# Squares of q and k in a normed 16-head attention: taken by ScalarE from PSUM instead of by GpSimd from the copies

### What does this kernel compute?

```python
def rmsnorm(x, g, eps=EPS):
    var = jnp.mean(jnp.square(x), axis=-1, keepdims=True)
    return x * jax.lax.rsqrt(var + eps) * g
...
x = x + _L1_xattn_ref(_layernorm(x, axis=-1), ctx_1024, L1_xattn_Wq, L1_xattn_Wk, L1_xattn_Wv, L1_xattn_Wo, L1_xattn_gq, L1_xattn_gk)
```

### What does the change do?

ACT squares each half of k and q straight from its PSUM bank, just ahead of the copy out of the same bank, and signals the semaphore that POOL's squares signalled. The loop of squares on POOL is gone. The copies still release the banks. The causal attention, which has no rmsnorm, emits what it did before.

```diff
@@ scalar
-        def copy(to, k, unit, n, scale=1.0):
+        def copy(to, squares, k, t, unit, n, scale=1.0):
             self.wait_proj(act, k, n)
-            act.activation(to, self.bank(k, unit)[:, :], ACT.Copy, scale=scale).then_inc(self.free_sem(k, unit), 1)
+            if self.normed:
+                act.activation(squares[:, half(t)], self.bank(k, unit)[:, :], ACT.Square).then_inc(self.squares_ready, 1)
+            act.activation(to[:, half(t)], self.bank(k, unit)[:, :], ACT.Copy, scale=scale).then_inc(
+                self.free_sem(k, unit), 1)
...
-                copy(self.k[:, half(0)], k, "k0", 1)
-                copy(self.k[:, half(1)], k, "k1", 2)
+                copy(self.k, self.k_sq, k, 0, "k0", 1)
+                copy(self.k, self.k_sq, k, 1, "k1", 2)
...
-                copy(self.q[:, half(0)], k, "q0", 3, q_scale)
+                copy(self.q, self.q_sq, k, 0, "q0", 3, q_scale)
...
-                copy(self.q[:, half(1)], k, "q1", 4, q_scale)
+                copy(self.q, self.q_sq, k, 1, "q1", 4, q_scale)
@@ gpsimd
-        def squares(h):
-            for name, src, dst in (("k", self.k, self.k_sq), ("q", self.q, self.q_sq)):
-                for t in range(NH):
-                    self.wait_emptied(pool, h, f"{name}{t}")
-                    pool.tensor_tensor(dst[:, half(t)], src[:, half(t)], src[:, half(t)],
-                                       ALU.mult).then_inc(self.squares_ready, 1)
...
-            if self.normed:
-                squares(k)
```

More of the change, by code:

```diff
@@ L669, in __init__ @@
         self.mix = [c.h[:, 0, :], c.h[:, 1, :], tail]
+        self.q_sq = self.k_sq = None
         if self.normed:
```

### What does the profiler show before the change?

How to read it: one execution, slowest core, us unless ns; L and a number is a source line. 1 busy time by engine, 2 the same in 40 slices (tenths; PEclk the granted TensorE clock), 3 DMA queues, 4 the chain that set the end, 5 groups by cost and what they waited for, 6 DMA issues and landing times.

```text
span 1673.2 us, 18714 instructions
## 1 busy us (share of the span) xinstructions
PE 1415.5 (85%) x6664; PEld 1067.7 (64%) x6664; DVE 1026.5 (61%) x1175; ACT 766.6 (46%) x1475; POOL 699.3 (42%) x388
## 2 busy tenths in 40 slices
PE   6776986999999999884786899999999669999765
PEld 4434455867677777543564788888887558887532
DVE  3664367977777777552575398888885543334454
ACT  2104326777777776433222455555554223333343
POOL 1000007876666666021451297555551355555000
PEclk8897897899999999966897699999999779999787
DMA  2000011111121110000220222222211254443000
GB/s 72 1 9 12 0 45 63 63 40 63 37 70 43 60 49 21 17 17 28 83 70 13 76 70 98 73 74 76 75 49 51 45 117 113 110 111 80 1 10 16
DMA packets 34218, 88.70 MB, mean 53 GB/s; under 512 B 4229, under 2 KB 11285, under 8 KB 33799
## 3 DMA queue, kind: packets, MB, share of 16 engines
q1 hardware_dynamic: 34143, 87.70, 17.8%
HBM read 85.12 MB, written 2.56 MB: 52 GB/s over the span
## 4 chain that ended last, share of the span: by engine, by line
PE 67%; ACT 11%; DVE 10%; DMA 5%; issue 3%; POOL 2%; SPq 0%; DVEq 0%; ACTq 0%; POOLq 0%
PE bank L1349 8%; PE bank L821 7%; PE bank L870 7%; PE bank L800 6%; PE bank L888 6%; PE bank L1366 5%; PE bank L851 4%; ACT arena L937 3%; DMA arena<-in_l1e_w_dram 3%; PE bank L1832 3%; PE bank L1800 3%; PE bank L809 2%; PE bank L829 2%; PE bank L117 2%; PE bank L1845 2%
## 5 line engine op out<-in xcount | busy, mean ns | idle before, releaser
L528 POOL TENSOR_TENSOR arena<-arena 128x1024 f32<-128x1024 f32 x64 | 165.9, 2592 | 95.1 <-DVE arena L537 95.1
L537 DVE TENSOR_TENSOR_SCAN arena<-arena 128x1024 f32<-128x1024 f32 x64 | 185.3, 2895 | 6.7 <-ACT arena L511 4.6
L937 ACT ACTIVATE arena<-bank,arena 128x256 f32<-128x256 f32 (+1 forms) x256 | 124.6, 500 | 139.1 <-DVE arena L1019 75.7
L522 POOL TENSOR_TENSOR arena<-arena 128x1024 f32<-128x1024 f32 x64 | 176.9, 2766 | 7.3 <-DMA arena<-s_bc_dram 7.3
L1101 POOL TENSOR_TENSOR squares<-arena 128x512 f32<-128x512 f32 x64 | 103.2, 1640 | 89.3 <-ACT arena L928 89.3
L1547 POOL TENSOR_TENSOR arena<-arena 128x512 f32<-128x512 f32 x68 | 96.0, 1419 | 94.1 <-DVE arena L1498 35.5
L1349 PE MATMUL bank<-h_high,w_high 128*128 128x512 f32 x272 | 110.3, 406 | 27.2 <-POOL w_low L1523 27.2
L1483 DVE TENSOR_TENSOR hidden_low<-arena,hidden_high 128x512 fp32r<-128x512 f32 x68 | 52.2, 803 | 104.2 <-ACT hidden_high L1412 104.1
L870 PE MATMUL bank<-arena 128*128 128x256 f32 (+1 forms) x512 | 113.3, 377 | 1.4 <-ACT arena L964 1.3
L1094 POOL TENSOR_TENSOR w_low<-arena,w_high 128x640 fp32r<-128x640 f32 (+3 forms) x32 | 51.3, 1603 | 139.4 <-ACT w_high L920 139.4
L1349 PE MATMUL bank<-h_low,w_high 128*128 128x512 f32 x272 | 108.9, 400 | 0.0
(11 more groups left out here) (269 smaller groups left out, 3595.8 us busy)
## 6 DMA issues: line engine op xcount, KB each, us to landing
arena<-s_bc_dram SPq DMA_DIRECT2D x32, 1024.0 KB, 5.4
arena<-l2e_share_dram SPq DMA_DIRECT2D x25, 512.0 KB
arena<-in_l2e_w_dram SPq DMA_DIRECT2D x25, 256.0 KB, 5.7
arena<-l1e_share_dram SPq DMA_DIRECT2D x9, 512.0 KB
arena<-in_l_out_dram SPq DMA_DIRECT2D x16, 256.0 KB, 2.6
arena<-in_l_even_dram SPq DMA_DIRECT2D x8, 512.0 KB, 6.5
arena<-in_l2e_w_dram SPq DMA_DIRECT2D x25, 128.0 KB, 5.9
arena<-in_l_even_dram SPq DMA_DIRECT2D x8, 320.0 KB, 5.8
```

What stands on the lines that cost most here:

```text
L522: pool.tensor_tensor(self.fed[e][:, :], self.du[:, e, :], self.bc[s][:, 0, :], ALU.mult).then_inc(self.fed_ready, 1)
L528: pool.tensor_tensor(self.state[e][:, :], self.state[e][:, :], self.bc[s][:, 1, :], ALU.mult).then_inc(self.weighed_ready, 1)
L537: dve.tensor_tensor_scan(self.state[e][:, :], self.decay[e][:, :, :].rearrange("p b l -> p (b l)"), self.fed[e][:, :], 0.0, ALU.mult, ALU. ...
L937: act.activation(self.probs[:, j, 0:seen], c.bank[2 + b][:, at:at + seen], ACT.Exp, bias=self.nbias[:, j:j + 1], scale=self.norm_scale[:, ...
```

### How long did it take before?

| | |
|---|---|
| time, median of 3 runs | 1678.55 us (1676.35 to 1679.1) |
| profiled execution: time, span | 1675.05 us, 1673.2 us |
| mean granted clock of TensorE | 0.889 |
| busy: PE, DVE, ACT, POOL | 1415.5, 1026.5, 766.6, 699.3 us |
| L1101, squares on POOL | 64 instructions, 103.2 us busy, mean 1640 ns |
| L928, copies of k and q on ACT (both attentions) | 128 instructions, 76.9 us busy, mean 604 ns |

### What happened to the run time?

The kernel now needs 1.8% more time.

The changed kernel takes 1709.86 us (median of 4 runs, 1702.45 to 1714.32), against 1678.49 us before. The ratio is 1.0185, 95% interval 1.0148 to 1.0222: slower by 31.4 us. The four runs of the changed kernel scatter over 12 us. Four of before lie within 3 us, but the 19 that were taken beside the experiments scatter over 13 us, 1668.73 to 1681.55 (median 1678.58), so a scatter of this size is not peculiar to the changed kernel. The profiled execution took 1710.53 us, with a span of 1708.8 us and a mean granted clock of 0.885.

A forecast was written before the change was run, and what follows sets the result against it. The prediction took the chain that PE and ACT hand to each other as the bound: 1678.55 us plus 37 (36 us for squares in 15 steps, about 1 us in head 0) gave 1715.6, forecast as 1715 us, range 1705 to 1724.

The forecast's parts named there:

- The path that it named: Normed attention: PE and ACT hand one chain to each other; PE's output projection starts 1.36 us late, released by v0's copy.
- taking the squares off POOL (GpSimd) shortens nothing: Normed attention: four squares, 6.53 us a step, leave POOL; they end long before PE's sums, so the chain gains nothing.
- The rival by which the relief of DVE and SBUF wins back more than the squares cost: Scans, key norms and accesses run less disturbed, each step wins back over 2.4 us; about 1672 us, chance of faster 0.03.
- ACT's idle time behind the copy can't absorb squares ahead of it: ACT's 2.84 us wait for PE's transposes lies behind where the squares go in, so it can't absorb them.
- The price of a square: Each 128x512 square from PSUM on ACT priced like a copy, 604 ns; four make 2.4 us a step.
- The clock: A longer idle stretch of PE may shift its granted clock either way; it widens the range, with nothing in the sum.
- ACT's path: Four squares ahead of v0's copy add 2.4 us a step, all on the chain in 15 steps: 36 us.

### Why was the prediction right?

The forecast was 1715 us, with a range of 1705 to 1724; the measured 1709.86 us (31.4 us slower) lies inside. The path that it named held. One term was sized too high, and another, which had only widened the range, was missing from the sum. That the two nearly cancel is luck.

The normed attention works on one head in each step, about 27 us long before. In a step ACT (ScalarE) copies k, q and then v0, the first half of v, out of PSUM. In 13 steps PE (TensorE) waits for v0's copy and then does an output projection of eight matmuls. Twelve steps lie between the first projection and the last.

**Main cause.** ACT's four squares of 128x512 a step stand ahead of v0's copy, the copy that PE waits for before its output projection. PE's waits for that copy grew from 17.8 to 40.4 us over 13 steps, 1.74 us each. Nine of the 13 projections then ran partly at half clock (5.37 us instead of 3.67). Of the 29.3 us that the twelve later steps lost, about 21 are the longer way through ACT and about 8 the net of the clock. With four squares a step on ACT as well, but behind v0's copy and read from the copies in SBUF, the kernel took 1683.74 us, a ratio of 1.0026 (1.0008 to 1.0045) to before, against 1.0185 for the change.

**That taking the squares off POOL (GpSimd) shortens nothing: right.** With the squares taken away from POOL and put nowhere the kernel took 1675.7 us, ratio 0.9997 (0.9974 to 1.002). With POOL squaring beside ACT it took 1705.41 us, and its twelve later steps 356.34 us against 356.30 with the change. The rival by which the relief of DVE and SBUF wins back more than the squares cost falls with these two: POOL's squares took 103.2 us of its time and the path never saw them. In the step of 573 to 606 us before the change they had begun behind an idle stretch of 5.73 us and ended at 585.32, and PE read none of them before 589.4. The forecast argued from PE's work at 592.06; that is the sums of q's squares, and those of k's squares had started at 589.55. They did not wait for POOL either, so the conclusion stands.

**That ACT's idle time behind the copy can't absorb squares ahead of it: right.** The idle time lies behind v0's copy, in ACT's wait for PE's transposes. It did not shrink but grew from 2.84 to 4.54 us, by the 1.70 us that the projection before the transposes got longer. The same idle time did absorb the squares when they were moved there; it fell to 0.77 us.

**The price of a square: too high.** The forecast took the duration of a copy, 0.60 us, four times: 2.4 us a step. Measured, the stretch from ACT's first instruction on k to the end of v0's copy grew from 6.04 to 7.79 us, by 1.75. A square is followed 0.47 to 0.50 us after its start by the next copy, though it shows a duration of 0.60 to 0.66 us, and this distance, not the duration, is what it adds to a chain: 1.93 us for four. About 0.2 us less was paid, since before the second copy of k had waited that long for PE. On the overlap the Trainium skill (ScalarE: Activation LUTs, What ACT_TABLE_LOAD costs) says that back-to-back ACTIVATEs overlap by about 93 ns; the trace agrees in kind, with 100 to 180 ns for the four squares of a step.

**The clock: left out of the sum.** The forecast said that a longer idle stretch of PE might shift the granted clock (full is 2.4 GHz, half 1.2 GHz) either way, and put nothing for it into the sum. It shifted both ways, and steps before and after can be told apart by it. Each of twelve steps before held one stretch at half clock, behind the sums of squares (0.50 from 595.0 to 598.2 us in one of them), and had a mean clock of 0.94 and about 27.25 us. After, eight steps of twelve hold a second such stretch, over the output projection: it begins 0.8 to 1.4 us behind the start of the projection, and so behind the 3.1 us in which PE had waited for v0's copy. These steps have 0.89 and 30.46 us. Four hold none: 1.00 and 28.1 to 28.3 us. So the second stretch and the first together cost about 2.3 us a step (30.46 - 28.15). With ten matmuls whose results nobody reads put into PE's wait of the changed kernel, all 13 projections took 3.67 us, the longest steps were 29.0 us, and the kernel took 1695.63 us: 14.2 us of the 31.4 went when the idle stretch was filled, and 17.1 us stayed. Not all of the 14.2 us is the projections': only four of its twelve steps hold the other stretch at half clock, where the changed kernel has it in eight and the kernel before in all twelve. On the fall behind a wait the Trainium skill (TensorE: Matmul & The Clock Gate, HAM oscillation — how this bites in real kernels) describes a loop whose waits between bursts lower the clock, so that each next burst starts cold; the trace agrees in part, as nine projections of 13 met the half clock, and those about 1 us behind their start.

**How the sum came out near the mark.** Two misses cancel in part, by luck. The forecast had 36 us for ACT's path, where 15 x 1.75 us are 26 us, and nothing for the clock. The twelve later steps hold 29.3 us of the difference between the traces: 12 x 1.75 = 21.0 us is the path (PE's waits grew by 1.74 us a step), and the other 8.3 us the net of the clock. That closes within a microsecond: a step at half clock in one place costs about 0.8 us over one at 1.00 (28.9 to 29.0 against 28.1 to 28.3 us, in the kernel with the ten matmuls), which the twelve steps before all paid, 10 us; the eight slower steps after pay 8 x 2.3 = 18 us.

Open: why the half clock misses the projection in some steps, at 347.30, 436.51, 555.99 and 675.48 us, where PE had waited 3.12 to 3.13 us too. The scatter of the runs goes with the clock: of the changed kernel's four, the fastest (1702.45 us) has a mean granted clock of 0.892 and the slowest (1714.32 us) 0.882; of the 19 runs of the kernel before, the fastest (1668.73 us) has 0.894 and the slowest (1681.55 us) 0.884. Whether that is a different number of such steps was not shown, since only one run of each was traced. Whether filling PE's wait would shorten the kernel before as well was not tried.

### What carries over to other kernels?

Before moving work from an idle engine to one on the chain, find the handoff that the other engine waits for, and look on which side of it the receiving engine is idle: four squares a step cost 31.4 us ahead of v0's copy and about 5 us behind it. Price added instructions by the distance between starts in the timeline, not by their duration. Where a change lengthens a wait of TensorE, put a price on the granted clock of what follows the wait too: here the clock made about 8 of 29 us, and filling the wait gave 14.2 us back.

### What did the runs show that was not expected?

- Adding ten useless matmuls a step (2.46 us) to the changed kernel made it 14.2 us faster: they brought the clock back on the output projections, and only four of twelve steps kept a stretch at half clock behind the sums of squares, against eight in the changed kernel and twelve in the kernel before.
- A step can be barely longer though its critical stretch of ACT grew by 1.75 us: 28.11 us against 27.23, because the stretch at half clock that each step before had held was absent from it (a clock of 1.00 against 0.94 over the step).
- Removing 103.2 us of work from GpSimd, whose longest square had taken 3.02 us against a median of 1.04, left the time where it was (ratio 0.9997, 0.9974 to 1.002).
